# Four graph layers on one core: another order of work around the score matmuls of the attention layers

### What is the reference?

```python
def _L1_gnn_ref(h, adj, Wq, bq, Wk, bk, Wv, bv, Wo, bo):     # L3 is the same with its own weights
    q = split_heads(h @ Wq.T + bq)
    k = split_heads(h @ Wk.T + bk)
    v = split_heads(h @ Wv.T + bv)
    scale = 1.0 / np.sqrt(D_HEAD)
    scores = jnp.einsum('bhqd,bhkd->bhqk', q, k) * scale
    mask = (adj == 0)[None, None, :, :]
    scores = jnp.where(mask, -jnp.inf, scores)
    attn = jax.nn.softmax(scores, axis=-1)
    out = jnp.einsum('bhqk,bhkd->bhqd', attn, v)
    out = out.transpose(0, 2, 1, 3).reshape(b, n, D_MODEL)
    return out @ Wo.T + bo
...
x = _layernorm(x + _L0_gnn_ref(x, adj, L0_gnn_W, L0_gnn_b), axis=-1)
x = _layernorm(x + _L1_gnn_ref(x, adj, ...), axis=-1)
x = _layernorm(x + _L2_gnn_ref(x, adj, ...), axis=-1)
x = _layernorm(x + _L3_gnn_ref(x, adj, ...), axis=-1)
```

### Which lines change?

Only the order of work in the attention layers changes, and one PSUM bank. On TensorE the second weighted sum of graph g-1 stands directly in front of the second scores of g, and the first weighted sum of g in front of the first scores of g+1 (with no wait between them but for their own inputs). The two halves of the keys and of the output projection are spread between the transposes instead of standing together. The values are projected into bank BANK_X instead of BANK_PROJ. On VectorE the maxima of heads 0 and 1 of the next graph, the reciprocals of the sums and the sum with the residual change their places; on ScalarE three exponentials and copies are swapped. The instructions and their number are the same.

```diff
@@ -693,9 +693,11 @@
                         last.then_inc(S["k_ps"], 1)
 
                 def v(g):
-                    pe.wait_ge(S["k_ready"], g.count(1, 1))
+                    pe.wait_ge(S["q_ready"], g.count(1, 1))
+                    if g.has(-2):
+                        pe.wait_ge(S["recip_t_ready"], g.count(1, -1))
                     for nt in range(NT):
-                        last = three_pass(ps[:, BANK_PROJ, nt * D:(nt + 1) * D],
+                        last = three_pass(ps[:, BANK_X, nt * D:(nt + 1) * D],
                                           [([xt[p][:, kt, nt * P:(nt + 1) * P] for p in (0, 1)],
                                             [W["v"][p][:, kt, :] for p in (0, 1)]) for kt in range(DT)])
                     last.then_inc(S["v_ps"], 1)
@@ -748,6 +750,8 @@
                     pe.wait_ge(S["recip_rep_ready"], g.count(1, 1))
                     if g.has(2):
                         pe.wait_ge(S["q_ready"], g.count(1, 3))
+                    if g.has(1):
+                        pe.wait_ge(S["v_ready"], g.count(1, 2))
                     for ot in range(DT):
                         for qt in range(NT):
                             last = nc.tensor.transpose(
@@ -760,7 +764,7 @@
                         pe.wait_ge(S["o_high"], g.count(1, 1))
                         pe.wait_ge(S["o_low"], g.count(1, 1))
                         if g.has(2):
-                            pe.wait_ge(S["v_ready"], g.count(1, 3))
+                            pe.wait_ge(S["k_ready"], g.count(1, 3))
                         else:
                             pe.wait_ge(S["y_summed"], g.count())
                     last = three_pass(ps[:, BANK_PROJ, nt * D:(nt + 1) * D],
@@ -777,38 +781,40 @@
                         q(g + 1)
                     if now:
                         transpose_probs(g, 0)
+                    if after:
+                        k(g + 1, 0)
+                    if before:
+                        transpose_recip(g + -1)
+                    if now:
+                        transpose_probs(g, 1)
                     if before:
                         pv(g + -1, 1)
                     if now:
-                        transpose_probs(g, 1)
-                    if before:
-                        transpose_recip(g + -1)
+                        scores(g, 1)
+                        transpose_probs(g, 2)
                     if after:
-                        k(g + 1, 0)
                         k(g + 1, 1)
                     if now:
-                        transpose_probs(g, 2)
-                        scores(g, 1)
                         transpose_probs(g, 3)
                     if after:
                         v(g + 1)
                     if now:
                         transpose_probs(g, 4)
-                        pv(g, 0)
-                        transpose_probs(g, 5)
+                    if before:
+                        project_out(g + -1, 0)
                     if g.has(2):
                         if after:
-                            pe.wait_ge(S["q_ready"], g.count(1, 2))
-                        if before:
-                            pe.wait_ge(S["recip_t_ready"], g.count())
+                            pe.wait_ge(S["v_ready"], g.count(1, 2))
                         self.pe_transpose_x(pe, g + 2)
-                    if before:
-                        project_out(g + -1, 0)
-                        project_out(g + -1, 1)
-                    if now:
-                        transpose_probs(g, 6)
+                    if now:
+                        transpose_probs(g, 5)
+                        pv(g, 0)
                     if after and not g.is_number(-1):
                         scores(g + 1, 0)
+                    if now:
+                        transpose_probs(g, 6)
+                    if before:
+                        project_out(g + -1, 1)
                     if now:
                         transpose_probs(g, 7)
                 return step
@@ -828,7 +834,7 @@
                     act.wait_ge(S["v_ps"], g.count(1, 1))
                     wait(act, S["pv_done"], g.count(2, -2))
                     nc.scalar.activation(v_sb[:, g.par, :, :],
-                                         ps[:, BANK_PROJ, :].rearrange("p (t d) -> p t d", t=NT), ACT.Copy
+                                         ps[:, BANK_X, :].rearrange("p (t d) -> p t d", t=NT), ACT.Copy
                                          ).then_inc(S["v_ready"], 1)
 
                 def exps(g, h):
@@ -861,10 +867,11 @@
 
                 def step(g):
                     now, after, before = g.has(0), g.has(1), g.has(-1)
+                    if now:
+                        exps(g, 0)
                     if before:
                         pt_odd(g + -1, 7)
                     if now:
-                        exps(g, 0)
                         exps(g, 1)
                     if after:
                         q_copy(g + 1)
@@ -878,14 +885,14 @@
                     if before:
                         o_high(g + -1)
                     if now:
+                        exps(g, 4)
                         pt_odd(g, 3)
-                        exps(g, 4)
                         exps(g, 5)
                     if after:
                         v_copy(g + 1)
                     if now:
+                        exps(g, 6)
                         pt_odd(g, 5)
-                        exps(g, 6)
                     if g.has(2):
                         self.act_xt_high(act, g + 2, S["v_ps"])
                     if now:
@@ -942,34 +949,39 @@
 
                 def step(g):
                     now, after, before = g.has(0), g.has(1), g.has(-1)
-                    if before:
-                        recip_sums(g + -1)
-                    if now:
+                    if g.is_number(0):
                         masked_max(g, 0)
                         masked_max(g, 1)
+                    if now:
                         masked_max(g, 2)
+                        masked_max(g, 3)
+                    if g.has(-2):
+                        y_sum(g + -2)
+                    if now:
                         pt_even(g, 0)
-                        masked_max(g, 3)
                     if g.has(-2):
                         self.dve_stats(dve, g + -2)
                     if before:
                         normalize_o(g + -1)
                     if now:
+                        masked_max(g, 4)
                         pt_even(g, 2)
+                        masked_max(g, 5)
+                        masked_max(g, 6)
+                        masked_max(g, 7)
                     if after:
                         k_copy(g + 1)
                     if now:
-                        masked_max(g, 4)
-                        masked_max(g, 5)
-                        masked_max(g, 6)
                         pt_even(g, 4)
-                        masked_max(g, 7)
                     if g.has(2):
                         self.dve_xt_low(dve, g + 2)
-                    if before:
-                        y_sum(g + -1)
+                    if after and not g.is_number(-1):
+                        masked_max(g + 1, 0)
                     if now:
                         pt_even(g, 6)
+                        recip_sums(g)
+                    if after and not g.is_number(-1):
+                        masked_max(g + 1, 1)
                 return step
 
 
```

More of the change, by code:

```diff
@@ L796, in step @@
                         transpose_probs(g, 4)
-                        pv(g, 0)
-                        transpose_probs(g, 5)
+                    if before:
+                        project_out(g + -1, 0)
                     if g.has(2):
                         if after:
-                            pe.wait_ge(S["q_ready"], g.count(1, 2))
-                        if before:
-                            pe.wait_ge(S["recip_t_ready"], g.count())
+                            pe.wait_ge(S["v_ready"], g.count(1, 2))
                         self.pe_transpose_x(pe, g + 2)
-                    if before:
-                        project_out(g + -1, 0)
-                        project_out(g + -1, 1)
+                    if now:
+                        transpose_probs(g, 5)
+                        pv(g, 0)
+                    if after and not g.is_number(-1):
+                        scores(g + 1, 0)
                     if now:
                         transpose_probs(g, 6)
-                    if after and not g.is_number(-1):
-                        scores(g + 1, 0)
+                    if before:
+                        project_out(g + -1, 1)
                     if now:
```

### Where does the old version spend its time?

One profiled execution on the slowest core, in us unless ns is written; L12 is line 12 of the kernel. 1 busy time (PEld: TensorE's weight loads), 2 busy tenths in 40 slices (PEclk: granted clock), 3 DMA queues, 4 the chain that ended last, 5 costly groups with the idle time before them and its releaser, 6 DMA issues.

```text
span 1481.5 us, 39719 instructions
## 1 busy us (share of the span) xinstructions
PE 1333.9 (90%) x11768; PEld 1089.3 (74%) x11768; DVE 1051.4 (71%) x3841; ACT 1035.4 (70%) x3187; POOL 586.6 (40%) x912
## 2 busy tenths in 40 slices
PE   6999979999999999999679997799999999999995
PEld 5888857777777777777568886577777777777773
DVE  5888656777777776777569996577776777777774
ACT  3444467777777777777558875677777777777774
POOL 3555413434434443434323332134443434334443
PEclk8999989999999999999989999999999999999998
DMA  4333200000100000000012221000010000100000
GB/s 139 104 114 114 87 37 30 30 30 28 42 28 28 28 35 35 28 28 22 36 72 99 109 104 64 37 30 31 30 37 34 28 28 28 42 28 28 28 29 22
DMA packets 50732, 71.68 MB, mean 48 GB/s; under 512 B 6000, under 2 KB 26096, under 8 KB 50672
## 3 DMA queue, kind: packets, MB, share of 16 engines
q1 hardware_dynamic: 50672, 70.93, 13.4%
HBM read 12.20 MB, written 8.39 MB: 14 GB/s over the span
## 4 chain that ended last, share of the span: by engine, by line
PE 50%; ACT 16%; issue 15%; DVE 14%; DVEq 1%; DMA 1%; SPq 1%; ACTq 1%; POOL 1%; POOLq 0%
PE ps L725 17%; PE ps L236 17%; ACT probs L840 12%; PE ps L740 9%; PE ps L712 3%; DVE probs_t L921 3%; ACT xt_h L408 2%; PE ps L753 2%; PE ps L400 1%; DVE probs L1115 1%; DVE stats L431 1%; DVE y_sb L940 1%; ACT probs_t L848 1%; DVE probs_t L1124 1%; DVE probs L913 1%
## 5 line engine op out<-in xcount | busy, mean ns | idle before, releaser
L840 ACT ACTIVATE probs<-probs,neg_max 128x256 f32<-128x256 f32 x1024 | 508.0, 500 | 11.4 <-DVE neg_max L913 11.4
L725 PE MATMUL ps<-ident,probs 128*128 128x128 f32 x2048 | 331.7, 285 | 76.6 <-DVE probs_t L921 44.3
L913 DVE CUSTOM_DVE_ANT_0 probs<-ps,mask 128x256 f32<-128x256 f32 x1024 | 367.8, 416 | 16.6 <-PE ps L712 16.5
L725 PEld LDWEIGHTS ps<-ident,probs 128*128 128x128 f32 x2048 | 218.1, 141 | 205.6 <-DVE probs_t L921 106.9
L848 ACT ACTIVATE probs_t<-ps 128x512 f32<-128x512 f32 x256 | 152.4, 595 | 244.7 <-PE ps L725 244.5
L921 DVE COPY probs_t<-ps 128x512 f32<-128x512 f32 x256 | 176.4, 689 | 117.8 <-PE ps L725 117.8
L647 POOL TENSOR_SCALAR recip_rep<-recip,defined 128x256 f32<-128x256 f32 x128 | 59.5, 475 | 423.9 <-DVE recip L926 423.9
L840 ACT ACTIVATION_READ_ACCUMULATOR probs<-probs,neg_max 128x1 f32 x1024 | 196.6, 192 | 0.0
L413 DVE TENSOR_TENSOR xt_l<-ps,xt_h 128x512 fp32r<-128x512 f32 x96 | 66.1, 688 | 158.6 <-ACT xt_h L408 158.6
L446 POOL TENSOR_SCALAR var_eps<-mean_var 128x2 f32<-128x2 f32 x128 | 24.5, 191 | 384.4 <-DVE mean_var L439 384.2
L712 PE MATMUL ps<-k_sb,q_sb 32*128 32x256 f32 x2048 | 148.5, 404 | 17.2 <-issue 17.2
(11 more groups left out here) (181 smaller groups left out, 3360.0 us busy)
## 6 DMA issues: line engine op xcount, KB each, us to landing
x_res<-y_out SPq DMA_DIRECT2D x96, 256.0 KB, 2.3
x_in<-x_res SPq DMA_DIRECT2D x96, 256.0 KB, 2.3
x_in<-in_x SPq DMA_DIRECT2D x32, 256.0 KB, 2.7
out_y<-y_out SPq DMA_DIRECT2D x32, 256.0 KB, 2.1
x_res<-in_L_gnn_W SPq DMA_DIRECT2D x3, 256.0 KB, 4.5
x_res<-in_L_gnn_Wq SPq DMA_DIRECT2D x2, 256.0 KB, 4.9
x_res<-in_L_gnn_Wk SPq DMA_DIRECT2D x2, 256.0 KB, 5.2
x_res<-in_L_gnn_Wv SPq DMA_DIRECT2D x2, 256.0 KB, 5.4
```

The source lines that it names most:

```text
L725: last = nc.tensor.transpose(ps[:, BANK_PT, kt * N + qt * P:kt * N + (qt + 1) * P], probs[:, h, qt, kt * P:(kt + 1) * P], ident[:])
L840: last = nc.scalar.activation(probs[:, h, qt, :], probs[:, h, qt, :], ACT.Exp, bias=neg_max[:, g.par, j:j + 1], scale=-1.0, accum_out=sums ...
L913: last = nc.vector.tensor_tensor_reduce(probs[:, h, qt, :], ps[:, BANK_S + h % HG, qt * N:(qt + 1) * N], mask[:, qt, :], -SCALE, HIGHEST, ...
```

### What were the times without the change?

| what | value |
|---|---|
| median of 3 runs | 1484.65 us (1482.64 to 1484.71) |
| profiled execution, its own time | 1483.62 us |
| profiled execution, span | 1481.5 us |
| TensorE busy, matmuls | 1333.9 us, 90% |
| TensorE busy, weight loads | 1089.3 us, 74% |
| VectorE busy | 1051.4 us, 71% |
| ScalarE busy | 1035.4 us, 70% |
| GpSimd busy | 586.6 us, 40% |
| mean DMA rate | 48 GB/s |

### What was expected?

The prediction took TensorE as the limit in 64 attention steps, with only its waits, at most 64 us, to gain. Per step 0.5 + 0.05 - 0.3 = 0.25 us, times 64 gives 16 us: about 1469 us, range 1440 to 1502.

### Faster or slower?

Slower: a run takes 1.2% more time than it did.

The changed kernel takes 1501.64 us (median of 4, 1500.82 to 1502.79) against 1484.68 us for the kernel before; the ratio is 1.0118, 95% interval 1.0101 to 1.0136. It is slower by 17 us, where 16 us of gain were forecast, and just inside the upper end of the range (1440 to 1502).

A forecast was written before the change was run, and what follows sets the result against it.

The forecast's parts named there:

- TensorE is the limit, and only waits can go: Attention layers, 64 graph steps: TensorE busy 93.88 of 100 us, idle 1.0 us a step; gain at most 64 us.
- The wait of 0.67 us before the last head's transposes falls to 0.15: TensorE before a step's last transpose: VectorE's copy ends about 1.4 us after the scores, so 0.5 us is gained.
- The weighted sum directly in front of the scores is worth about 0.05 us a step: TensorE's entry into the scores, 0.17 us twice a step: up to 0.3 us saved if shared, 0.05 counted.
- Three new waits of 0.1 us each, 0.3 in sum: Key copy behind maxima of heads 4 to 7, and later copies of heads 0 and 2: 0.3 us lost a step.
- The strongest other way, late copies holding TensorE 0.35 us each and 1517 us: Late key copy and copies of heads 0 and 2 make the step 0.5 us longer; slower given 0.26.

### Why was the prediction wrong?

The kernel got slower, 1484.7 to 1501.6 us, where 1469 was forecast. **The main cause is the place of two VectorE instructions in its fixed list:** the key copy behind the maxima of heads 5 to 7, and the sum with the residual behind those of heads 2 and 3. Both empty the PSUM bank that TensorE writes next, so each is a gate at which TensorE waits until VectorE has finished its maxima. With both moved in front of those maxima and nothing else altered, the changed kernel took 1451.0 us, 50.6 us less; the key copy alone gave 30.5 us of it, the residual sum alone 19.1 us. Without these two waits the change would have been a gain of 33 us over the kernel before. That 1501.6 us still lies in the range of 1440 to 1502 is no merit of the forecast, since its sum had the opposite sign.

*TensorE is the limit, and only waits can go.* TensorE was the limit: it went from 93.88 to 91.66 us busy in 100, with the same instructions and full granted clock. Its waits in 500 us rose from 28.6 to 41.3 us. One wait went that the forecast had not counted, for exponentials (8.5 us in those 500 before, none after). And waits are not all that can go, as the weighted sum below shows.

*The wait of 0.67 us before the last head's transposes falls to 0.15.* It fell to 0.39. The first maximum starts 0.33 us after TensorE has gone on from the scores to its next group (411.15 to 411.48), and the copy behind the two maxima ends at 412.17 + 0.69 = 412.86, 1.7 us after the scores and not 1.4. The hand-over from engine to engine had been left out.

*The weighted sum directly in front of the scores is worth about 0.05 us a step.* The two follow each other with 1.00 us from start to start, as much as from a weighted sum to transposes before, so a second entry into small tiles is indeed saved. By the rows that is worth more than 0.05: in the kernel before, the transposes of a head took 0.53 to 0.59 us from start to start when the weighted sum or the scores came next, and in the changed kernel 0.41 when a projection did (402.57 to 402.98). Four entries into small tiles a step became two. With the 0.17 us that the weight loads show as idle at an entry, this is an estimate of 0.34 us a step, 22 us in 64. No run shows this saving by itself. But the sum has another use, missed in the forecast: it fills TensorE while ScalarE and VectorE finish the previous transposes, so that VectorE is free when the scores come. With the sums moved back to where they had stood, and all else as changed, the kernel took 1513.8 us, 12 more; the waits for head copies doubled from 26.1 to 52.2 us in 500. So the place of the sums is not what made the change slower. Nor is it a gain by itself: in the kernel before, with only the sums moved, the time was 1600.9 us, 117 more, as they had been covering the copies of heads 0 and 4 (0.79 us of wait each once uncovered).

*Three new waits of 0.1 us each, 0.3 in sum.* This is the step that failed. The places were named in part (the key copy, heads 0 and 2) and one was missed: the residual sum had been seen only as something taken out of the way of a copy, and not as what the next key projection waits for. The sizes were guesses, although 2.8 us of maxima in front of the key copy had been counted. Measured in one step as idle: key copy 0.40, residual sum 0.24 (in 17 of some 29 steps), copy of head 2 0.44 us; head 0's copy cost nothing. By the times of the kernels, the first two cost 30.5 / 64 = 0.48 and 19.1 / 64 = 0.30 us a step, 0.79 together, against 0.3 for all.

*The strongest other way, late copies holding TensorE 0.35 us each and 1517 us.* This was nearly what happened, with the residual sum in the place of head 0's copy, and 0.3 us a step longer instead of 0.5. Over 64 steps, +0.30 us a step (two steps from start to start of the scores take 33.98 us after and 33.38 before) makes 19 us, and 17 were measured.

How the forecast could have been made: in the trace VectorE takes its list in order. The second half of the keys was projected before 404.38, and its copy began only at 406.31, right behind the last maximum. The Trainium skill, "TensorE: Matmul & The Clock Gate", section "Architectural detail: the array is 16× 32×32, not 1× 128×128", says that ScalarE and VectorE are strict FIFO; the trace agrees. The sum, from rows of these traces, would have been: after the scores, a hand-over of 0.3 us, four maxima at 0.69 (2.8), a head copy (0.6), a key copy (0.8), 4.5 us in all. TensorE in that time has three transposes (0.4 each), half the keys (0.7) and the values (1.5), 3.4 us. The difference of about a microsecond is waited for, partly at the copy of head 2 and the rest at the key copy.

That moving the key copy and the residual sum forward no longer helps once the sums stand apart was also run: with all three moves the kernel took 1514.4 us, against 1513.8 with the sums apart alone. There a different chain (transposes, ScalarE, VectorE, first maximum, head copy) closes the step.

Left open: how the 33 us below the kernel before divide. The estimate of 22 us for fewer entries into small tiles is not tested, and the values' new bank and the swaps on ScalarE were not tried by themselves.

### What carries over to other kernels?

When engines run fixed lists, ask of each instruction that empties a buffer which one waits for it, and add up all that its own engine does between the last common event and it; set that against what the waiting engine has to do meanwhile. A filler moved away from one wait uncovers it: price both ends of a move. Here two gates on one closed chain added up (30.5 and 19.1 us alone, 50.6 together), and the same two were worth nothing once another chain closed the step (1514.4 against 1513.8 us), so find the chain before pricing a wait.

### What was not expected of the hardware?

- A wait can cost TensorE more than the idle time in its row. The wait for the key copy shows 0.40 us idle, but the distance of the starts went from 1.00 to 0.35 us, 0.65 less, when it was opened: matmul ends are modelled, and the 0.60 us shown for the four transposes cover part of the wait. The wait for the residual sum shows 0.24 us, and that distance fell from 0.84 to 0.36. The distance in one step says too much in its turn: over 64 steps the two moves gave 0.48 and 0.30 us a step.
- Going from matmuls on column tiles straight to matmuls on row tiles cost no more than going from them to transposes: 1.00 us from the start of the weighted sum in both, the latter in the kernel before (405.00 to 406.00).
